# Attention and ternary feed-forward on one core: three score banks and three side banks in place of two and four

### Which function is being tuned?

```python
def attn(x, w_in, w_out, rms_w):            # x is the layer-normalised input
    y = x * rsqrt(mean(x * x) + 1e-6) * rms_w
    y = einsum('bsm,cm->bsc', y, w_in)
    q, k, v = y[..., :2048], y[..., 2048:2560], y[..., 2560:]     # 32, 8 and 8 heads of 64
    q, k = rope(q), rope(k)
    qk = where(causal, einsum('bghsd,bgxpd->bghsp', q, k) * 64 ** -0.5, -inf)
    o = einsum('bghsp,bgxpd->bghsd', softmax(qk), v)
    return x + einsum('bsc,mc->bsm', o, w_out)

def ffn(x, W_up, W_gate, W_down):           # weights: clip(round(W / scale), -1, 1) * scale
    return einsum('bse,de->bsd', silu(x @ up.T) * (x @ gate.T), down)

x = x + attn(layernorm(x))
x = x + ffn(layernorm(x))
```

### What does the change do?

Score tiles rotate over three banks instead of two, and the last step's tile of a group is put in bank 1, so that the first of the next group can take bank 0. Side items rotate over three banks instead of four. The hand-written lists of steps for projections and pieces are replaced by a rule that spreads them evenly over ranges of steps. The transfer of the keys of the second chunk in the opening is made without a condition.

```diff
-SBANKS = 2
-SIDE = 4
+SBANKS = 3
+SIDE = 3
 OBANKS = 2
...
 def score_bank(i):
-    return i % SBANKS
+    return i % SBANKS if i < STEPS - 1 else 1
...
-JOB_STEPS = ((0, 2, (4, 8, 12, 16)), (0, 3, (34, 40, 46, 52)), (1, 0, (78, 87, 97, 106)), (1, 1, (134, 137, 141, 144)))
-
-PIECE_STEPS = {(0, 4): (0, 8), (0, 5): (8, 16), (0, 6): (16, 24), (0, 7): (24, 32), (0, 8): (32, 42), (0, 9): (42, 52),
-               (0, 10): (52, 62), (0, 11): (62, 72), (0, 12): (72, 87), (0, 13): (87, 102), (0, 14): (102, 117),
-               (0, 15): (117, 132), (1, 0): (132, 139), (1, 1): (139, 146), (1, 2): (146, 153), (1, 3): (153, STEPS)}
+PIECE_SLOTS = {(0, 1): (0, 32), (0, 2): (32, 72), (0, 3): (72, 132), (1, 0): (132, STEPS)}
...
-    jobs = {n: ("proj", ahead, TPC * c + t) for ahead, c, steps in JOB_STEPS for t, n in enumerate(steps)}
+    jobs = {}
+
+    def place(slots, ahead, c):
+
+        for t in range(TPC):
+            jobs[slots[t * len(slots) // TPC]] = ("proj", ahead, TPC * c + t)
+
+    place(range(4, 20), 0, 2)
+    place(range(34, 58), 0, 3)
+    place(range(78, 116), 1, 0)
+    place(range(134, 148), 1, 1)
     pieces = {n: [] for n in range(STEPS)}
-    for (ahead, u), (begin, end) in PIECE_STEPS.items():
-        for i in range(KEY_TILES[u]):
-            pieces[begin + i * (end - begin) // KEY_TILES[u]].append((ahead, u, i))
+    for (ahead, c), (begin, end) in PIECE_SLOTS.items():
+        chunk = [(ahead, u, i) for u in range(HG * c, HG * (c + 1)) for i in range(KEY_TILES[u])]
+        for n, piece in enumerate(chunk):
+            pieces[begin + n * (end - begin) // len(chunk)].append(piece)
...
-            if ("k", 1, 0, 1) in TRANSFERS:
-                keys(0, 1, 0, 0)
+            keys(0, 1, 0, 0)
```

### What did one profiled run look like?

How to read it: one execution, slowest core, us unless ns; L and a number is a source line. 1 busy time by engine, 2 the same in 40 slices (tenths; PEclk the granted TensorE clock), 3 DMA queues, 4 the chain that set the end, 5 groups by cost and what they waited for, 6 DMA issues and landing times. The chain is left out here.

```text
span 2038.3 us, 55132 instructions
## 1 busy us (share of the span) xinstructions
PE 1935.4 (95%) x21382; PEld 1184.9 (58%) x21382; DVE 1234.5 (61%) x3284; ACT 932.2 (46%) x1969; POOL 1421.2 (70%) x1627
## 2 busy tenths in 40 slices
PE   4799989999999999999999999999969998999998
PEld 3466656666666666666666666666634443444443
DVE  6587558757866875886687588668625552121221
ACT  4355645555655555565555556555632211121110
POOL 1599979989999998999899899999930001131221
PEclk8799999999999999999999999999989999999999
DMA  6233263223224322322522332242246620000000
GB/s 205 58 66 46 46 158 65 46 50 76 44 53 87 61 46 55 71 46 51 98 51 46 59 66 46 51 81 52 38 155 227 217 83 1 16 5 21 5 16 21
DMA packets 301572, 136.79 MB, mean 67 GB/s; under 512 B 248336, under 2 KB 285456, under 8 KB 299792
## 3 DMA queue, kind: packets, MB, share of 16 engines
q1 hardware_dynamic: 301328, 133.43, 28.5%
HBM read 49.48 MB, written 25.17 MB: 37 GB/s over the span
## 5 line engine op out<-in xcount | busy, mean ns | idle before, releaser
L789 POOL TENSOR_TENSOR pl<-p 128x512 f16<-128x512 f32 (+3 forms) x1280 | 1136.3, 919 | 108.2 <-ACT p L637 107.0
L637 ACT ACTIVATE p<-a_ps 128x512 f32<-128x512 f32 (+3 forms) x1280 | 674.3, 532 | 606.1 <-PE a_ps L570 384.4
L704 DVE TENSOR_REDUCE mpart<-a_ps 128x1 f32<-128x512 f32 x768 | 514.2, 685 | 117.6 <-PE a_ps L554 114.7
L586 PE MATMUL a_ps<-v,p 128*128 128x65 f16 x4352 | 527.7, 193 | 14.9 <-POOL pl L789 11.3
L588 PE MATMUL a_ps<-v,p 128*128 128x64 f16 x4352 | 530.1, 194 | 0.0
L590 PE MATMUL a_ps<-v,pl 128*128 128x65 f16 x4352 | 526.9, 192 | 0.0
L586 PEld LDWEIGHTS a_ps<-v,p 128*128 128x128 bf16 x4352 | 412.1, 97 | 121.6 <-issue 16.8
L588 PEld LDWEIGHTS a_ps<-v,p 128*128 128x128 bf16 x4352 | 405.8, 97 | 103.2 <-issue 0.2
L554 PE MATMUL a_ps<-k_hl,q_hh 128*128 128x512 f16 (+3 forms) x1280 | 441.3, 350 | 24.6 <-issue 12.4
L569 PE MATMUL a_ps<-q_hh,k_hl 128*128 128x512 f16 (+3 forms) x1280 | 444.4, 347 | 2.5
L570 PE MATMUL a_ps<-q_lm,k_h 128*128 128x512 f16 (+3 forms) x1280 | 444.8, 347 | 0.0
(11 more groups left out here) (96 smaller groups left out, 2268.2 us busy)
## 6 DMA issues: line engine op xcount, KB each, us to landing
attn_scratch<-o_turn SPq DMA_DIRECT2D x64, 256.0 KB, 2.8
p_att<-attn_scratch SPq DMA_DIRECT2D x32, 512.0 KB, 4.3
raw<-ffn_t SPq DMA_DIRECT2D x12, 1024.0 KB, 5.0
wraw<-w_in_t SPq DMA_DIRECT2D x8, 768.0 KB, 5.0
resid_scratch<-raw SPq DMA_DIRECT2D x4, 1024.0 KB, 4.3
raw<-w_out_t SPq DMA_DIRECT2D x1, 4096.0 KB, 16.8
x<-resid_scratch SPq DMA_DIRECT2D x4, 1024.0 KB, 7.5
out<-x SPq DMA_DIRECT2D x16, 256.0 KB, 2.1
```

What stands on the lines that cost most here:

```text
L586: nc.tensor.matmul(o, weights, v[:, par, j, 0:VU], start=(j == 0 and t == 0), stop=False, skip_group_check=True)
L637: nc.scalar.activation(p32[:, i % RING, r * P:CHUNK], sbank(i)[:, r * P:CHUNK], ACT.Exp, scale=SCALE).then_inc(exp_done, 1)
L704: nc.vector.reduce_max(mpart[:, u % 2, t, kk:kk + 1], bank, AX.X).then_inc(maxs_used, 1)
L789: nc.gpsimd.tensor_tensor(pl[:, i % RING, cols], p32[:, i % RING, cols], p_high[:, i % RING, cols], ALU.subtract).then_inc(low_ready, 1)
```

### How fast was the old version?

| | |
|---|---|
| time, median of 3 runs | 2040.19 us (2038.43 to 2040.96) |
| the profiled execution's own time | 2040.19 us |
| span in the profile | 2038.3 us |
| mean granted TensorE clock | 0.983 |
| PE busy | 1935.4 us (95%) |
| POOL busy | 1421.2 us (70%) |
| DVE busy | 1234.5 us (61%) |
| ACT busy | 932.2 us (46%) |

### What did the forecast say?

The prediction took TensorE to set the time (busy 157.6 of 160 us of attention). It summed 13 + 2 us of side-bank waits less 5.6 us of score waits to about +9 us: 2049 us, range 2036 to 2066.

### Faster or slower?

Slower: a run takes 1.1% more time than it did.

The kernel after takes 2062.94 us (median of 4 runs, 2061.39 to 2064.14), the kernel before 2040.58 us (median of 4 runs) beside it: 22.4 us more, a ratio of 1.011 with a 95% interval of 1.0094 to 1.0127. The span went from 2038.3 to 2060.6 us.

What follows compares the result with a forecast made beforehand.

Steps and rivals of the forecast that it cites:

- The rewritten tables change nothing: Job and piece tables: the rule gives the same steps as the lists it replaces, so no change from them.
- TensorE sets the time, so side-bank waits add in full: Attention: TensorE is busy 157.6 of 160 us, so any wait of it lands in the end.
- the waits of weight loads that the prediction counted: Waits for VectorE before a piece, with four side banks: 11.0 us in 29 times.
- A place that binds costs up to one item, about 0.8 us: Side items where VectorE is already late: one bank fewer costs such a place up to one item, about 0.8 us.
- Two such places in each of 8 groups, and 2 us from others: Places where VectorE also splits weights: two per group give 13 us; some places that clear today add 2 us.
- The piece that it read: Piece at 704.82, where VectorE also splits weights: already waited 0.43 us with four banks.
- clear today: Side-item places without a wait with four banks: some were to wait with three, adding 2 us.
- one place, where the third item behind came 0.84 us after the bank was free: Projection around 735 us: third item behind starts 735.40 against 734.56, so it still clears with three banks.
- The third score bank saves 5.6 us: First score matmuls: a third bank can remove TensorE's waits for ScalarE, 5.6 us in 23 waits.

### Why the prediction had the direction right and the size wrong

The main cause: one side bank fewer. TensorE's side work in attention is projections and pieces (the products whose row maximum VectorE takes), and each side item needs a bank that VectorE has read out. With three side banks and the old two score banks the kernel takes 2063.97 us, as much as with the whole change (2062.94 us), against 2040 us before. TensorE bounds the attention (busy 157.6 of 160 us), and what each piece started later because VectorE hadn't left a bank went into the end. The places below are steps of a group of heads, 160 in each of 8 groups. The time lay inside the range, but the forecast growth was 9 us and the measured one 22.4.

- **The rewritten tables change nothing.** Right: both rules give the same steps, and both traces have the same 21382 matmuls in the same order.
- **TensorE sets the time, so side-bank waits add in full.** Right for the matmuls' later starts: compared matmul by matmul, four places in a group put TensorE 21.8 us later in sum, and the span grew by 22.3. It doesn't hold for the waits of weight loads that the prediction counted. Those grew by 34.2 us, from 11.0 to 45.2, and a part of them passed while earlier matmuls still ran.
- **A place that binds costs up to one item, about 0.8 us.** About right in size: 0.73, 0.92 and 0.88 us, and 0.60 us net at the start of a group.
- **Two such places in each of 8 groups, and 2 us from others.** This step failed. There are four: the fourth piece of a group, step 54, step 69 and step 89. Only step 69 is at a weight split, which the prediction named, and it occurs in 7 groups: 0.80 x 7 = 5.6 us, where the prediction had 13. The piece that it read (0.43 us late with four banks) is a later one, at step 73, and loses nothing more with three. The places that "clear today" cost 0.60 x 7 (start of a group) + 0.73 x 8 (step 54) + 0.88 x 7 (step 89) = 16.2 us, where it had 2. For projections it looked at one place, where the third item behind came 0.84 us after the bank was free, and took it for all. That projection stands on a step with one piece, so three full steps lie between. The projections of steps 52 and 87 share their step with a second piece, which goes right behind them and is also read first. Moving just these two projections by one step took the kernel from 2063 to 2050.5 us; the same move with four side banks gained nothing (2042.9 against 2040.0 us). The start of a group, where TensorE runs pieces with nothing between while VectorE is still held by the last unit's output, wasn't looked at either. With these two projections and the weight split both moved, and the last unit's output normalised later, the kernel took 2047.6 us: the losses at steps 69 and 89 were gone and 0.16 us was left behind step 52, but the start of a group lost 0.81 us in place of 0.60. So for that place the cause is read from the trace and no run has removed it.
- **The third score bank saves 5.6 us.** This failed too. The wait did vanish, but the gain didn't last. At steps 148 and 151 TensorE comes 0.59 us earlier, and at 154 to 156 it loses 0.57 us of it again, waiting for GpSimd's low halves of the weights before the value matmuls. GpSimd runs there without a pause, before and after alike, and takes the same 16.1 us for it from its first tile to its next pause. It sets the pace of the value matmuls in that stretch. (The profile puts some of these waits down to ScalarE, whose exponential of the same step had ended 4.5 us earlier.) The kernel before, GpSimd and then the first value matmul of step 150 (start, duration, idle before):

```profile
787.04 1.04 POOL L789 TENSOR_TENSOR pl<-p 128x512 f16<-128x512 f32 x1 [0.72 <-ACT p L637]
...
794.35 8.75 POOL L789 TENSOR_TENSOR pl<-p 128x512 f16<-128x512 f32 x10
803.26 3.75 POOL L789 TENSOR_TENSOR pl<-p 128x512 f16<-128x512 f32 x5 [0.17 <-ACT p L637]
```
```profile
795.54 0.19 PE L586 MATMUL a_ps<-v,p 128*128 128x65 f16 x1 [0.47 <-POOL pl L789]
```

  and after:

```profile
796.30 1.04 POOL L794 TENSOR_TENSOR pl<-p 128x512 f16<-128x512 f32 x1 [0.71 <-ACT p L642]
...
803.62 8.76 POOL L794 TENSOR_TENSOR pl<-p 128x512 f16<-128x512 f32 x10
812.54 1.82 POOL L794 TENSOR_TENSOR pl<-p 128x512 f16<-128x512 f32 x2 [0.16 <-ACT p L642]
```
```profile
804.81 0.19 PE L591 MATMUL a_ps<-v,p 128*128 128x65 f16 x1 [0.79 <-POOL pl L794]
```

  The 0.25 us saved at step 23 is lost again ahead of the scores of step 32, and to GpSimd too. The value matmuls of step 26 stand right before these scores. After the change they start 0.14 us after GpSimd has ended its tile of step 26:

```profile
662.21 1.05 POOL L794 TENSOR_TENSOR pl<-p 128x512 f16<-128x512 f32 x1
...
663.40 0.19 PE L591 MATMUL a_ps<-v,p 128*128 128x65 f16 x1
```

  In the kernel before they start 0.15 us after it (656.64 against 656.49), so TensorE had no time in hand there. GpSimd takes the same 11.1 us without a pause from its tile of step 17 to the end of this one in both kernels. With the third score bank taken out, and the side banks left at three, the time moved from 2062.9 to 2064.0 us, and the intervals of the two overlap. So the third bank is worth about 1 us or nothing, not 5.6.

The sum as it should have been written: 21.8 us for four places, and about 0 for the score bank.

The Trainium skill, "Perfetto Trace Analysis", section "Optimization Strategy", says that the same gap repeating on the engine that should be saturated can mean too few buffers for the next tile. The trace agrees: the gap of 0.56 us behind the projection of step 52 comes in every group, at one and the same step. The same page, section "Matmul Optimizations", asks to use all eight PSUM banks. Here that was worth about 1 us, inside the noise (2063.97 us with three side banks and one bank idle, 2062.94 with all eight in use), while moving a bank from the side items to the scores, with all eight in use before and after, cost 22.4 us.

### What carries over to other kernels?

How long a ring of buffers must be is set at the worst place of the schedule, not by the average load: look for the steps where several items are issued close together behind one whose reader is slow, and compare the start of the item that takes a bank again with the end of the read that frees it, at every kind of place. One place that clears proves nothing for the others. A wait that a change removes is a gain only if the next slow engine isn't saturated in the steps behind it; and where two kernels run one engine's instructions in the same order, subtracting the start times shows each loss and each give-back to a tenth of a microsecond.

### What did the runs show that I had not expected?

The new waits are the same to a hundredth of a microsecond in every group (0.73 us in all 8, 0.88 in 7), although the runs of one kernel differ by several microseconds. Part of the scatter lies elsewhere. From step 32 to step 33 the scores stand 1.22 to 2.87 us apart, from group to group and from kernel to kernel, and the banks don't explain it: in the sixth group it is 2.74 us in the kernel after and 1.23 in the one with the same banks and two projections moved. What does was not followed. In the second group the pause between the scores of steps 8 and 9, 2.74 us in all other groups, is 11.86 us in the kernel before, 11.26 after and 9.76 to 12.64 in the other four kernels. The trace puts the longest wait of the kernel before down to a transfer of queries:

```profile
PE a_ps L554 <- DMA q_hh<-qk_hi: 7.5, 1, 7.5
```

At the start of this group the one load of the output weights is issued, 4096 KB that take 16.8 us to land, and behind it on the same queue stand the transposing transfers of the queries. The queue of the kernel before (start, duration):

```profile
256.83 0.57 SPq L424 DMA_DIRECT2D wraw<-w_in_t  x1
257.45 0.51 SPq L493 DMA_DIRECT2D raw<-w_out_t  x1
258.06 9.67 SPq L442 DMA_TRANSPOSE q_lm<-qk_lo  x1
267.78 1.26 SPq L433 DMA_TRANSPOSE q_hh<-qk_hi  x1
```

Issuing the first transfer behind the load takes 9.67 us, where such a one takes 1.19 us at 287.61, further on in the same group, and the queries of the next piece wait behind it. That the load is the cause was read from this order and not tried by moving it.
